# Moving the carried addition of message sums from VectorE to ScalarE and GpSimd

### Which function is being tuned?

```python
idx_i, idx_j = pair_indices                      # target and source of each edge
x = atomic_embedding @ W_in
W_ij = shifted_softplus(f_ij @ W_f1 + b_f1) @ W_f2 + b_f2
x_ij = x[idx_j] * (W_ij * f_ij_cutoff)           # one message per edge
out = jax.ops.segment_sum(x_ij, idx_i, num_segments=N_ATOMS)   # this sum
return shifted_softplus(out @ W_o1 + b_o1) @ W_o2 + b_o2
```

### Which lines change?

ScalarE copies the product from PSUM to SBUF (`m_part`), together with the factor of the group (`m_keeps`). GpSimd then does the carried step in two operations: previous block times the factor, then plus the copied product. The one-hot alone stays on VectorE. TensorE now waits for ScalarE's copy of two groups earlier, and SyncE issues all 264 KB loads, those that GpSimd had issued too.

```diff
@@ -1583,16 +1583,17 @@
 
 
     nc, o = k.nc, 1
-    LOAD, HOT, SUM, ADD = 6, 2, 1, 0
+    LOAD, HOT, SUM, TAKE, ADD = 6, 2, 1, 1, 0
     S, H = 2 * U, U
-    stages = Stages(k, dict(onehot_ready=HOT, summed=SUM, added=ADD, kept=ADD))
-    onehot_ready, summed, added, kept = stages.sems
+    stages = Stages(k, dict(onehot_ready=HOT, summed=SUM, carried=TAKE, shrink=ADD, added=ADD, kept=ADD))
+    onehot_ready, summed, carried, shrink, added, kept = stages.sems
     wait, start = stages.wait, stages.start
-    loads_in, by_pool = k.loads_in, k.gathered
-    s_load, s_pool = [k.since(x) for x in loads_in], [k.since(x) for x in by_pool]
+    loads_in = k.loads_in
+    s_load = [k.since(x) for x in loads_in]
     with ExitStack() as own:
         rows, hot = k.sb(own, "m_rows", [P, S, KG, MW]), k.sb(own, "m_hot", [P, H, KG, P])
-        cur = k.sb(own, "m_cur", [P, U, D])
+        cur, part = k.sb(own, "m_cur", [P, U, D]), k.sb(own, "m_part", [P, U, D])
+        keeps = k.sb(own, "m_keeps", [P, U])
         spread = [P, KG, P]
         with nc.Block() as block:
             @block.sync
@@ -1600,60 +1601,61 @@
                 now = Counts(sp)
 
                 def load(g, a):
-                    if a % 2 == 0:
-                        wait(sp, now, summed, g, a, S)
-                        e0 = first_edge(sp, k, o, g + a)
-                        sp.dma_start(rows[:, a % S, :, :].rearrange("p q c -> p (q c)"),
-                                     k.mrec[bass.ds(e0, GE), :].rearrange("(p q) c -> p (q c)", q=KG)).then_inc(loads_in[a % S], 16)
+                    wait(sp, now, summed, g, a, S)
+                    e0 = first_edge(sp, k, o, g + a)
+                    sp.dma_start(rows[:, a % S, :, :].rearrange("p q c -> p (q c)"),
+                                 k.mrec[bass.ds(e0, GE), :].rearrange("(p q) c -> p (q c)", q=KG)).then_inc(loads_in[a % S], 16)
                 skewed(sp, (LOAD, load), counts=now, turn=S)
-                for u in range(0, S, 2):
+                for u in range(S):
                     sp.wait_ge(loads_in[u], s_load[u] + len(range(u, NG + LOAD, S)) * 16)
 
             @block.gpsimd
             def _(pool):
                 now = Counts(pool)
 
-                def load(g, a):
-                    if a % 2:
-                        wait(pool, now, summed, g, a, S)
-                        pool.sem_inc(k.begun, 1)
-                        e0 = first_edge(pool, k, o, g + a)
-                        pool.dma_start(rows[:, a % S, :, :].rearrange("p q c -> p (q c)"),
-                                       k.mrec[bass.ds(e0, GE), :].rearrange("(p q) c -> p (q c)", q=KG)).then_inc(by_pool[a % S], 16)
-                skewed(pool, (LOAD, load), counts=now, turn=S)
-                for u in range(1, S, 2):
-                    pool.wait_ge(by_pool[u], s_pool[u] + len(range(u, NG + LOAD, S)) * 16)
+                start(pool, shrink, added)
+
+                def add(g, a):
+                    u = a % U
+                    wait(pool, now, carried, g, a)
+                    wait(pool, now, added, g, a, 1)
+                    wait(pool, now, kept, g, a, U)
+                    pool.sem_inc(k.begun, 1)
+                    nc.gpsimd.tensor_scalar(cur[:, u, :], cur[:, (u - 1) % U, :], keeps[:, u:u + 1], None, ALU.mult)\
+                        .then_inc(shrink, 1)
+                    wait(pool, now, shrink, g, a)
+                    pool.sem_inc(k.begun, 1)
+                    nc.gpsimd.tensor_tensor(cur[:, u, :], cur[:, u, :], part[:, u, :], ALU.add).then_inc(added, 1)
+                skewed(pool, (ADD, add), counts=now, turn=S)
 
             @block.vector
             def _(dve):
                 now = Counts(dve)
                 k.link(dve, nc.vector.memset(cur[:, :, :], 0.0))
                 k.link(dve, nc.vector.memset(k.acc[:, :, :], 0.0))
-                start(dve, onehot_ready, added)
+                start(dve, onehot_ready)
 
                 def one_hot(g, a):
                     u = a % S
-                    in_sem, since = (by_pool[u], s_pool[u]) if u % 2 else (loads_in[u], s_load[u])
-                    dve.wait_ge(in_sem, now(g, since + 16 * (a // S + 1), 16 // S))
+                    dve.wait_ge(loads_in[u], now(g, s_load[u] + 16 * (a // S + 1), 16 // S))
                     wait(dve, now, summed, g, a, H)
                     nc.vector.scalar_tensor_tensor(
                         hot[:, a % H, :, :], k.iota_b[:, :].unsqueeze(1).to_broadcast(spread), k.gbase[:, bass.ds(g + a, 1)],
                         rows[:, u, :, M_SRC].bitcast(I32).unsqueeze(2).to_broadcast(spread), ALU.add, ALU.is_equal)\
                         .then_inc(onehot_ready, 1)
 
-                def add(g, a):
-                    u = a % U
-                    wait(dve, now, summed, g, a)
-                    wait(dve, now, added, g, a, 1)
-                    wait(dve, now, kept, g, a, U)
-                    nc.vector.scalar_tensor_tensor(cur[:, u, :], cur[:, (u - 1) % U, :], k.gsame[:, bass.ds(g + a, 1)],
-                                                   k.psum[a % 2][:, 0:D], ALU.mult, ALU.add).then_inc(added, 1)
-                skewed(dve, (HOT, one_hot), (ADD, add), counts=now, turn=S)
+                skewed(dve, (HOT, one_hot), counts=now, turn=S)
 
             @block.scalar
             def _(act):
                 now = Counts(act)
-                start(act, kept)
+                start(act, carried, kept)
+
+                def take(g, a):
+                    wait(act, now, summed, g, a)
+                    wait(act, now, added, g, a, U)
+                    nc.scalar.activation(keeps[:, a % U:a % U + 1], k.gsame[:, bass.ds(g + a, 1)], ACT.Copy)
+                    nc.scalar.activation(part[:, a % U, :], k.psum[a % 2][:, 0:D], ACT.Copy).then_inc(carried, 1)
 
                 def keep(g, a):
                     wait(act, now, added, g, a)
@@ -1663,7 +1665,7 @@
                     w = window(act, k, o, g + a)
                     nc.scalar.activation(k.acc[:, w, 0:D], cur[:, a % U, :].unsqueeze(1), ACT.Copy).then_inc(kept, 1)
 
-                skewed(act, (ADD, keep), counts=now, turn=S)
+                skewed(act, (TAKE, take), (ADD, keep), counts=now, turn=S)
 
             @block.tensor
             def _(pe):
@@ -1673,14 +1675,14 @@
                 def total(g, a):
                     u = a % S
                     wait(pe, now, onehot_ready, g, a)
-                    wait(pe, now, added, g, a, 2)
+                    wait(pe, now, carried, g, a, 2)
                     for q in range(KG):
                         last = nc.tensor.matmul(k.psum[a % 2][:, 0:D], hot[:, a % H, q, :], rows[:, u, q, 0:D],
                                                 start=q == 0, stop=q == KG - 1)
                     last.then_inc(summed, 1)
                 skewed(pe, (SUM, total), counts=now, turn=S)
     for u in range(S):
-        k.since.passed(16 * len(range(u, NG + LOAD, S)), by_pool[u] if u % 2 else loads_in[u])
+        k.since.passed(16 * len(range(u, NG + LOAD, S)), loads_in[u])
 
 
 def filter_messages(k):
```

### What does the profiler show before the change?

One profiled execution on the slowest core, in us unless ns is written; L12 is line 12 of the kernel. 1 busy time (PEld: TensorE's weight loads), 2 busy tenths in 40 slices (PEclk: granted clock), 3 DMA queues, 4 the chain that ended last, 5 costly groups with the idle time before them and its releaser, 6 DMA issues. The chain is left out here.

```text
span 9858.0 us, 278307 instructions
## 1 busy us (share of the span) xinstructions
PE 7538.4 (76%) x57296; PEld 5600.6 (57%) x57518; DVE 7116.1 (72%) x29791; ACT 4104.3 (42%) x8284; POOL 6164.9 (63%) x6542
## 2 busy tenths in 40 slices
PE   3699999986777777779678888888856666666666
PEld 1344455545565565669566666666635555555555
DVE  6577777776666677789667777777777777777777
ACT  4366666652111111123355555555544444444444
POOL 4777777745777777742077666666536656555653
PEclk7555555557667778789799999999989889888888
DMA  6455555543343444468222222222212222222221
GB/s 184 107 143 145 148 150 151 150 127 97 108 111 112 114 115 116 118 196 261 86 57 53 52 50 49 49 46 47 45 32 47 44 44 44 43 44 43 44 44 42
DMA packets 1004536, 901.62 MB, mean 91 GB/s; under 512 B 689489, under 2 KB 748241, under 8 KB 1003732
## 3 DMA queue, kind: packets, MB, share of 16 engines
q0 software_dynamic: 243504, 527.67, 20.1%
q10 hardware_dynamic: 309878, 261.00, 9.5%
q1 hardware_dynamic: 450734, 109.26, 5.2%
HBM read 664.32 MB, written 248.93 MB: 93 GB/s over the span
## 5 line engine op out<-in xcount | busy, mean ns | idle before, releaser
L2303 POOL DMA_INDIRECT r_far<-node_table,r_rows x1568 | 1485.6, 947 | 969.6 <-issue 504.4
L2012 POOL DMA_INDIRECT a_far<-attention_table,a_rows x1568 | 1480.1, 944 | 939.1 <-issue 550.9
L1765 POOL DMA_INDIRECT message_records<-hs,f_pos x1564 | 1516.0, 969 | 632.0 <-issue 421.9
L1376 POOL DMA_INDIRECT near<-split_table,t_rows x1568 | 1512.0, 964 | 481.8 <-issue 476.9
L1849 ACT ACTIVATE f_hot_t<-banks 128x512 bf16<-128x512 bf16 x444 | 265.1, 597 | 1727.7 <-PE banks L1878 1658.3
L1889 PE MATMUL banks<-near,f_hot_t 128*128 x5292 | 533.0, 261 | 470.8 <-DVE hs L1818 465.0
L1564 PE MATMUL banks<-near,w_f 20*128 20x512 f32 x784 | 807.7, 1130 | 26.7 <-DVE list_store L1452 25.6
L1555 PE MATMUL banks<-near,t_hot 128*128 x5292 | 693.5, 304 | 163.6 <-SPq L1351 100.5
L2461 PE MATMUL banks<-r_far,r_share 128*128 x3528 | 599.1, 321 | 272.9 <-DVE r_share L2371 236.0
L1555 PEld LDWEIGHTS banks<-near,t_hot 128*128 128x128 bf16 x5292 | 585.9, 135 | 307.2 <-issue 222.6
L1889 PEld LDWEIGHTS banks<-near,f_hot_t 128*128 128x128 bf16 x5292 | 423.9, 116 | 568.4 <-issue 548.1
(11 more groups left out here) (460 smaller groups left out, 19140.7 us busy)
## 6 DMA issues: line engine op xcount, KB each, us to landing
list_store<-soft_groups ACTq DMA_DIRECT2D x447, 256.0 KB
soft_groups<-near ACTq DMA_DIRECT2D x392, 256.0 KB
m_rows<-message_records SPq DMA_DIRECT2D x223, 264.0 KB
m_rows<-message_records POOLq DMA_DIRECT2D x223, 264.0 KB
near<-split_table,t_rows POOLq DMA_INDIRECT x1568
a_far<-attention_table,a_rows POOLq DMA_INDIRECT x1568
r_far<-node_table,r_rows POOLq DMA_INDIRECT x1568
message_records<-hs,f_pos POOLq DMA_INDIRECT x1564
```

The source lines that it names most:

```text
L1376: pool.indirect_dma_start(far[:, u * KG + q, :], None, k.table3[:, :], bass.IndirectOffsetOnAxis(ap=rows[:, u, q, C_SRC:C_SRC + 1].bitcast ...
L1765: pool.indirect_dma_start(k.mrec[:, :], bass.IndirectOffsetOnAxis(ap=pos[:, u, q:q + 1], axis=0), msg[:, u * KG + q, :], None)\
L2012: pool.indirect_dma_start(far[:, u, q, 0:D + 2], None, k.gtable[:, :], bass.IndirectOffsetOnAxis(ap=rows[:, a % R, q, C_SRC:C_SRC + 1].bit ...
L2303: pool.indirect_dma_start(far[:, u, q, 0:D], None, k.table[:, :], bass.IndirectOffsetOnAxis(ap=rows[:, a % R, q, M_DST - M_SRC:M_DST - M_S ...
```

### How long did it take before?

| what | before |
|---|---|
| median of 3 runs | 9864.55 us (9863.84 to 9866.43) |
| the profiled execution | 9859.76 us, span 9858.0 us |
| mean granted TensorE clock, whole span | 0.802 |
| the stage: first and last one-hot start (442 of them in the trace) | 4291.0 and 4744.9 us |
| granted TensorE clock in that stage, from 4300 us on | 1.00 |
| DMA in that stage: mean rate, busy share of its engines | 262 GB/s, about 0.86 |

### What did the forecast say?

TensorE's near-1 us a group was taken to fill the message sums. One-hot 0.747 plus GpSimd 0.8 made 1.55, less early starts 1.5 us; 440 x 0.47 = 207 us more gave about 10,070 us, range 9,870 to 10,280.

### What happened to the run time?

Change in run time: +3.7%.

| | before | after |
|---|---|---|
| median | 9865.67 us (8 runs) | 10228.92 us (8 runs) |
| ratio | | 1.0367 (95% interval 1.0356 to 1.0379) |
| the profiled execution | 9859.76 us | 10229.11 us |
| message sums: first one-hot to the first addition of the next stage on VectorE | 472.7 us | 775.5 us |
| attention edges: first to last `a_rel` | 2284.9 us | 2439.9 us |

The account below looks back on a forecast made before the run.

Parts of the forecast that it names:

- Slower, because GpSimd's serial chain joins a stage without slack: Message sums: GpSimd gains a serial chain where no engine has much slack; slower at chance 0.76, about 10,070 us.
- Two GpSimd operations of 0.40 us, about 1.0 us with hand-offs, level with the old period if nothing disturbs them: GpSimd in the message sums: multiply and add, 0.8 us for two, about 1.0 with hand-offs, against 1.03 us a group.
- ScalarE's three operations take 0.9 us a group and just fit: ScalarE in the message sums: two new copies, 0.285 and 0.31 us, beside the old 0.31 us, 0.9 us a group.
- The one-hot and GpSimd's operations can't run together; with the one-hot's 0.747 us beside their 0.8 us a group costs 1.5 us: Message sums, likeliest disturbance: SBUF reads by VectorE and GpSimd exclude each other, 0.747 + 0.8 = 1.55, less early starts 1.5 us.
- The sum, 1.5 us a group and 207 us in all: Message sums: 440 groups each 0.47 us longer, 207 us more, for a total of about 10,070 us.
- No effect outside the stage: Later stages: the prediction named no change there; its 207 us were all in the message sums.
- The bound on a gain, under 40 us, and the way to it: both run together, GpSimd at 0.35 us each, steadier loads: Message sums: TensorE's 66.8 us idle time bounds the gain, under 40 expected; running together gives 9,835 us; faster at chance 0.13.

### Why was the prediction right in direction and missed in size?

The prediction gave 10,070 us, range 9,870 to 10,280; 10,228.92 us was measured.

**Main cause.** The carried addition took one VectorE operation of 0.341 us. On GpSimd it became a chain of two operations, 0.602 and 0.452 us when undisturbed, with 0.25 and 0.18 us of idle time before them. Nothing overlaps inside that chain, and each group needs the one before: 1.49 us a group. Waiting behind VectorE's one-hot lengthened the two operations by another 0.25 us. So the pace went from 1.03 to 1.74 us a group and the message sums from 472.7 to 775.5 us. With the carried step alone put back on VectorE the sums took 449.4 us; with one of the two GpSimd operations left out they took 541.5 us.

- *Slower, because GpSimd's serial chain joins a stage without slack.* This held: GpSimd waited for itself, and the other engines, in a ring, for GpSimd.
- *Two GpSimd operations of 0.40 us, about 1.0 us with hand-offs, level with the old period if nothing disturbs them.* This step failed. With the one-hot's column numbers moved to PSUM, so that nothing lengthened GpSimd's operations, a group still took 1.49 us: 1.05 us of operations where 0.8 was assumed, and 0.44 us of idle time before them where 0.2 was. The rate of a 1570-column subtraction, 0.26 us for 128 columns, was too low for a short operation; the cast (0.622 us) and the select (0.502 us) of 128 columns, which stood beside it in the trace before, were nearer to the two prices.
- *ScalarE's three operations take 0.9 us a group and just fit.* This held: they took 0.203 + 0.258 + 0.309 = 0.77 us, and with the carried step back on VectorE the stage ran at 1.00 us a group with all three.
- *The one-hot and GpSimd's operations can't run together; with the one-hot's 0.747 us beside their 0.8 us a group costs 1.5 us.* The mechanism was shown and its size was wrong. GpSimd's operations that began during a one-hot were longer, save 46 additions that began within 0.04 us of its start, where the one-hot took 1.00 to 1.04 us instead, and four operations that began in its last 0.14 us; with the one-hot reading one operand from SBUF, all of them had one length. But this gave back 109 us, 0.25 us a group, where the sum had 0.7 (1.5 less 0.8): 238 of the 440 multiplications and 158 of the 440 additions did not begin during a one-hot at all and kept their length. The Trainium skill (SBUF — State Buffer, two separate sides) says that a VectorE operation with two SBUF inputs and a GpSimd operation reading SBUF exclude each other for a whole instruction. The trace agrees in kind: a 0.45 us addition took 0.90 us when it began 0.17 us into a one-hot. It ended 0.32 us after that one-hot, less than its own 0.45 us, so by the measurement some part of the two does overlap.
- *The sum, 1.5 us a group and 207 us in all.* The stage took 1.74 us a group and lost 303 us. The sum had the chain at its operations' 0.8 us alone, without the 0.2 us of hand-offs counted just before; it measured 1.49 us. The waiting stood at 0.7 us and measured 0.25. The two errors partly cancelled, so it is in part luck that the stage came out no further from the forecast.
- *No effect outside the stage.* This was assumed without a word, and it failed. VectorE's program lost 36 instructions in this stage, which moved the loops of later stages. The attention edges gained a stall of 2.4 us in each of 54 turns and lost 155.0 us; the relation edges, where a stall of that kind became smaller (from 217.1 to 65.2 us, with 101.2 us of waits for TensorE beside it), won 84.7 us. With 36 idle increments put back into VectorE's program the attention edges took 2285.9 us (2284.9 before), the relation edges 2502.8 (2490.8 before), and the total fell by 58 us. The Trainium skill (Runtime: NRT & Kernel Launch, Instruction fetch mechanics) says that an engine holds two blocks of instructions and that a taken branch to a target outside them must fetch by DMA before going on. The trace agrees: packets of the queue that brings instructions rose from 13 to 285 in the attention stage with the stall and fell to 14 with the padding. Which block limits the loop crosses was not measured.
- *The bound on a gain, under 40 us, and the way to it: both run together, GpSimd at 0.35 us each, steadier loads.* In the changed kernel GpSimd's operations took more than 0.35 us each and did wait behind the one-hot. Nothing contradicts the bound: with the carried step on VectorE and the loads on SyncE the stage was 23 us shorter than before.

So the 363 us are about 303 us in the edited stage, 194 of them the undisturbed chain and 109 the waiting behind the one-hot, and about 60 us net of code placement.

### What carries over to other kernels?

Price a step that moves to GpSimd by short operations of about its own size in the trace, and add the idle time between dependent operations: here the hand-offs of a two-operation chain cost 0.44 us a group, more than VectorE's whole step of 0.341 us. When VectorE runs beside it, ask how many SBUF operands its operations have; here one operand moved to PSUM removed all lengthening of GpSimd's operations. And compare stages, not only totals: here 36 instructions fewer in VectorE's program changed an untouched stage by 155 us, and putting idle instructions back showed that this was the reason.

### What did the runs show that was not expected?

Where a loop stands in VectorE's program changed an untouched stage by 155 us (6.8% of 2284.9 us), visible as "issue" waits (waits for nothing that the profile shows) once per turn of the loop and as packets of the queue that brings instructions. Reading the one-hot's column numbers from PSUM as f32 instead of from SBUF as bf16 hardly lengthened it: 751 ns, against 747 in the kernel before, where GpSimd did no arithmetic beside it.

The GpSimd operations that a one-hot lengthened ended a nearly fixed time after it: in the median 0.47 us for the 0.602 us multiplication and 0.31 us for the 0.452 us addition. So in this kernel about 0.13 to 0.14 us of an operation ran beside the one-hot, and the rest came behind it.
